# Softmax inverses through a score bank and DRAM, and a new order of the attention slot

**Trace summary.** One profiled execution on the slowest core, in us unless ns is written; L12 is line 12 of the kernel. 1 busy time (PEld: TensorE's weight loads), 2 busy tenths in 40 slices (PEclk: granted clock), 3 DMA queues, 4 the chain that ended last, 5 costly groups with the idle time before them and its releaser, 6 DMA issues.

```text
span 453.8 us, 6130 instructions; the slowest of 8 cores (448.2 to 453.8 us)
## 1 busy us (share of the span) xinstructions
PE 393.8 (87%) x1926; PEld 252.8 (56%) x1926; DVE 272.0 (60%) x643; ACT 215.5 (47%) x512; POOL 197.4 (44%) x166
## 2 busy tenths in 40 slices
PE   6986978999899898889778999869975699979997
PEld 3553656776555564555444565535544356756774
DVE  1582788558766465466555567544882335795555
ACT  3632452546547254645454565534463334435443
POOL 2327683468634354344333364423410035644552
PEclk9997998999989799999999999988998999999999
DMA  7904900000003324442334443344384300000000
GB/s 172 305 18 113 348 4 1 2 0 1 0 1 19 15 16 22 25 23 15 18 21 21 25 22 19 15 86 25 19 204 39 19 0 3 0 0 2 23 2 23
DMA packets 14703, 19.11 MB, mean 42 GB/s; under 512 B 3056, under 2 KB 12016, under 8 KB 14416
## 3 DMA queue, kind: packets, MB, share of 16 engines
q1 hardware_dynamic: 14240, 15.57, 26.2%
q0 software_dynamic: 432, 3.15, 2.4%
HBM read 10.85 MB, written 3.67 MB: 32 GB/s over the span
## 4 chain that ended last, share of the span: by engine, by line
PE 33%; SPq 13%; DVE 13%; DMA 11%; issue 5%; POOL 2%; ACT 0%; DVEq 0%; POOLq 0%; ACTq 0%
SPq L385 13%; DMA inv_bc<-inv_t 11%; PE misc_ps L709 4%; DVE neg_max L1364 3%; PE misc_ps L696 2%; PE gate_or_scores L649 2%; PE out_or_transposed L429 2%; DVE swapped L1357 2%; PE up_or_scores L649 2%; PE out_or_transposed L431 2%; PE out_or_transposed L430 2%; PE up_or_scores L429 2%; PE up_or_scores L431 2%; DVE by_cos L1356 2%; PE up_or_scores L430 1%
## 5 line engine op out<-in xcount | busy, mean ns | idle before, releaser
L1010 POOL TENSOR_TENSOR hidden_lo<-hidden,hidden_hi 128x512 fp32r<-128x512 f32 x56 | 73.2, 1307 | 87.5 <-ACT hidden_hi L874 86.7
L869 ACT ACTIVATE hidden<-gate_or_scores 128x512 f32<-128x512 f32 x63 | 37.6, 599 | 79.3 <-PE gate_or_scores L431 79.0
L1313 DVE TENSOR_TENSOR hidden<-hidden,up_or_scores 128x512 f32<-128x512 f32 x63 | 43.0, 684 | 43.7 <-PE up_or_scores L431 38.7
L1083 POOL TENSOR_TENSOR swapped<-swapped,rot_q 128x512 f32<-128x512 f32 x16 | 20.3, 1268 | 79.7 <-DVE swapped L1357 79.7
L936 ACT COPY e_cols<-out_or_transposed 128x512 f32<-128x512 f32 x32 | 18.8, 589 | 59.2 <-PE out_or_transposed L672 59.2
L874 ACT CAST hidden_hi<-hidden 128x512 fp32r<-128x512 f32 x63 | 38.7, 616 | 15.6 <-PE out_or_transposed L431 9.6
L1293 DVE TENSOR_TENSOR hidden<-hidden,weights_or_transposed 128x512 f32<-128x512 f32 x60 | 40.9, 681 | 6.5 <-PE weights_or_transposed L538 6.5
L696 PE MATMUL misc_ps<-e_cols,v 128*64 128x512 f32 (+3 forms) x256 | 38.4, 440 | 2.7 <-DVE e_cols L1373 2.7
L1386 DVE TENSOR_TENSOR stage<-misc_ps,inv_bc 128x512 f32<-128x512 f32 x16 | 11.1, 692 | 48.1 <-DMA inv_bc<-inv_t 42.7
L1083 POOL TENSOR_TENSOR swapped<-swapped,rot_k 128x512 f32<-128x512 f32 x16 | 20.5, 1282 | 38.5 <-DVE swapped L1357 17.4
L429 PE MATMUL out_or_transposed<-hidden_hi,w 128*128 128x512 f32 x68 | 36.1, 531 | 1.4 <-POOL hidden_lo L1010 1.2
(11 more groups left out here) (180 smaller groups left out, 914.6 us busy)
## 6 DMA issues: line engine op xcount, KB each, us to landing
inv_bc<-inv_t SPq DMA_DIRECT2D x128, 32.0 KB, 4.4
stage<-in_w_ffn SPq DMA_DIRECT2D x2, 768.0 KB, 12.0
stage<-in_w_attn SPq DMA_DIRECT2D x3, 512.0 KB, 5.2
w_split_scratch<-w SPq DMA_DIRECT2D x2, 768.0 KB, 11.6
w_split_scratch<-w SPq DMA_DIRECT2D x1, 1536.0 KB, 13.7
w<-w_split_scratch POOLq DMA_DIRECT2D x2, 768.0 KB, 8.4
w<-w_split_scratch POOLq DMA_DIRECT2D x1, 1536.0 KB, 13.4
stage<-in_w_ffn SPq DMA_DIRECT2D x2, 576.0 KB, 8.2
```

The costliest lines, as they stand in the source:

```text
L1010: tt(lo[:], hidden_at(k)[:], hi[:].bitcast(F32), ALU.subtract).then_inc(lo_up, 1)
L1083: tt(swapped[kind][:], swapped[kind][:], rot[kind][:, T:], ALU.mult).then_inc(sin_up, 1)
L1313: nc.vector.tensor_mul(h[:], h[:], up_ps[k % 2][:]).then_inc(up_used, 1)
```

**Timings so far.**

| what | before |
| --- | --- |
| median of 3 runs (lowest to highest) | 455.07 us (453.51 to 456.64) |
| profiled execution, its time | 455.55 us |
| its span on the slowest core (all cores) | 453.8 us (448.2 to 453.8) |
| busy TensorE / VectorE / ScalarE / GpSimd | 393.8 / 272.0 / 215.5 / 197.4 us |
| chain that ended last: TensorE, SyncE's queue, VectorE, DMA | 33%, 13%, 13%, 11% of the span |
| of it the spread of the inverses: its issues, its landing | 13%, 11% of the span |
| spread of the inverses: issues, size, issue to landing (lowest, median, highest) | 128, 32 KB, 3.1, 4.4, 5.0 us |
| VectorE idle before the products with the inverses, for DMA | 42.7 us |

**Computes.**

```python
x = x + 0.5 * ffn(layernorm(x))          # 32 routed experts (top 8) and a shared one
x = x + attn(layernorm(x))
x = x + 0.5 * ffn(layernorm(x))
...
def attn(x):                             # x [16, 512, 128], 16 heads of 64
    q, k, v = split(x @ W_qkv); q, k = rotary(q), rotary(k)
    s = where(causal, q @ k.T / 8, -1e9)
    p = softmax(s)                       # exp(s - max), each row times 1 / its sum
    return (p @ v).reshape(...) @ W_out
```

**Patch.** The inverses of pair m go, by a later transpose, into 128 columns of a score bank that the scores of group 1 leave free (the last pair's stay in `qk_ps`); the spread is one store to DRAM and two loads; `take_o` comes behind the first maxima; output burst, centring, logits and routing stand behind the block of values; steps of norms 3 and 4 move, their variances into free columns of score banks too.

```diff
+SPARE = 3 * P
...
-        var_banks = (qk_ps, qk_ps, qk_ps, misc_ps, misc_ps, qk_ps)
+        var_ps_at = [qk_ps[:, 0:SUB]] * 3 + [up_ps[1][:, SPARE:SPARE + SUB], gate_ps[1][:, SPARE:SPARE + SUB],
+                                            qk_ps[:, 0:SUB]]
...
+        inv_dram = nc.dram_tensor("inv_scratch", [4 * KB, P], F32, kind="Internal").ap()
...
+        def inv_t_bank(m):
+            return s_bank(m + 1, 1, 0)[0:2 * KB, SPARE:SPARE + P] if m + 1 < HEAD_PAIRS else qk_ps[0:2 * KB, 0:P]
...
                 def spread_inverse(m):
 
+                    rows = inv_dram[m % 2 * 2 * KB:(m % 2 + 1) * 2 * KB, :]
                     sp.wait_ge(inv_t_up, m + 1)
+                    sp.dma_start(rows, inv_t[m % 2][:]).then_inc(inv_out, 16)
+                    sp.wait_ge(inv_out, 16 * (m + 1))
                     for e in range(2):
-                        for j in range(KB):
-                            row = e * KB + j
-                            sp.dma_start(inv_bc[m % 2][e * D:(e + 1) * D, j * P:(j + 1) * P],
-                                         inv_t[m % 2][row:row + 1, :].unsqueeze(1).broadcast_to([1, D, P])).then_inc(inv_in, 16)
+                        line = rows[e * KB:(e + 1) * KB, :].rearrange("(a j) q -> a (j q)", a=1)
+                        sp.dma_start(inv_bc[m % 2][e * D:(e + 1) * D, :], line.broadcast_to([D, T])).then_inc(inv_in, 16)
...
                     b, kind, hp = r // HEADS, r % 2, r // 2 % HP
                     need(pe, proj_taken, r)
-                    if kind == 1 and r // 2 > 1:
-                        pe.wait_ge(inv_t_up, r // 2 - 1)
...
+                    if group == 1 and m > 0:
+                        inverse_t(m - 1)
+                        if m - 1 in (1, 10):
+                            var_mm(3 if m == 2 else 4)
...
                     pe.wait_ge(inv_up, m + 1)
-                    pe.wait_ge(proj_taken, min(2 * m + 5, 2 * HEAD_PAIRS))
-                    nc.tensor.transpose(qk_ps[0:2 * KB, 0:P], inv_sum[m % 2][:], ident[:]).then_inc(inv_t_ps, 1)
+                    nc.tensor.transpose(inv_t_bank(m), inv_sum[m % 2][:], ident[:]).then_inc(inv_t_ps, 1)
...
-                    inverse_t(m)
                     transposes(m, 1)
-                    in_attention(m)
                     if m + 2 < HEAD_PAIRS:
                         project(2 * (m + 2) + 1)
                     transposes(m, 2)
                     if more:
                         scores(m + 1, 1)
                     if last:
+                        inverse_t(m)
                         gate_mm(GATES_AHEAD[1])
...
                     if last:
                         up_mm(GATES_AHEAD[0])
+                        up_mm(GATES_AHEAD[1])
+                    in_attention(m)
                     transposes(m, 4)
                     if more:
                         scores(m + 1, 2)
-                    if last:
-                        up_mm(GATES_AHEAD[1])
+                    if m in (1, 10):
+                        rstd_mm(3 if m == 1 else 4)
                     transposes(m, 5)
...
                     if m == 1:
-                        pe.wait_ge(var_taken, 4)
-                    if m == 2:
                         pe.wait_ge(normed, 4)
...
                 def take_inverse(m):
+
                     dve.wait_ge(inv_t_ps, m + 1)
-                    nc.vector.tensor_copy(inv_t[m % 2][:], qk_ps[0:2 * KB, 0:P]).then_inc(inv_t_up, 1)
+                    if m + 1 < HEAD_PAIRS:
+                        dve.wait_ge(s_ps, 2 * (3 * (m + 1) + 1) + 2)
+                    nc.vector.tensor_copy(inv_t[m % 2][:], inv_t_bank(m)).then_inc(inv_t_up, 1)
...
                 def head_pair(m):
                     more = m + 1 < HEAD_PAIRS
-                    if m > 0:
-                        take_o(m - 1)
                     if m + 2 < HEAD_PAIRS:
                         take_projection(2 * (m + 2))
                     inverse(m)
+                    if more:
+                        maxima(m + 1, 0)
+                    if m > 0:
+                        take_o(m - 1)
...
+                    if m + 2 < HEAD_PAIRS:
+                        take_projection(2 * (m + 2) + 1)
+                    take_inverse(m)
+                    if m in (1, 10):
+                        take_var(3 if m == 1 else 4)
+                    if more:
+                        maxima(m + 1, 1)
```

More of the change, by code:

```diff
@@ L326, in program @@
         av_ps, o_up = sem("av_ps"), sem("o_up")
-        inv_up, inv_in = sem("inv_up"), sem("inv_in")
+        inv_up, inv_out, inv_in = sem("inv_up"), sem("inv_out"), sem("inv_in")
         inv_t_ps, inv_t_up = sem("inv_t_ps"), sem("inv_t_up")
@@ L452, in var_mm @@
                     pe.wait_ge(squared, n + 1)
-                    if var_banks[n] is norm_ps[n]:
+                    if n == 1:
                         pe.wait_ge(centered, n + 1)
-                    if n == 3:
-                        pe.wait_ge(o_up, 1)
                     for j in range(SUB):
-                        last = nc.tensor.matmul(var_banks[n][:, j:j + 1], sq[:, j * P:(j + 1) * P], mean_col[:],
+                        last = nc.tensor.matmul(var_ps_at[n][:, j:j + 1], sq[:, j * P:(j + 1) * P], mean_col[:],
                                                 start=True, stop=True)
@@ L466, in rstd_mm @@
                     if n in (3, 4):
-                        pe.wait_ge(o_up, 2 if n == 3 else 10)
+                        pe.wait_ge(o_up, 1 if n == 3 else 10)
                     nc.tensor.matmul(norm_ps[n][:], ones[:], diag[:].rearrange("p j t -> p (j t)"),
@@ L729, in in_attention @@
                         center_mm(3)
-                    if m == 1:
-                        var_mm(3)
-                    if m == 2:
-                        rstd_mm(3)
                     if m % BURST == 0 and m > 0:
@@ L737, in in_attention @@
                         center_mm(4)
-                    if m == 10:
-                        rstd_mm(4)
                     if m == 11:
@@ L767, in head_pair @@
                         values(V_LEAD + m, qk_ps)
-                    if m == 9:
-                        var_mm(4)
                     if last:
                         up_mm(GATES_AHEAD[0])
+                        up_mm(GATES_AHEAD[1])
+                    in_attention(m)
                     transposes(m, 4)
@@ L787, in head_pair @@
                     if m == 9:
-                        pe.wait_ge(var_taken, 5)
+                        pe.wait_ge(centered, 5)
                     if m == 10:
@@ L943, in head_pair @@
                     more, last = m + 1 < HEAD_PAIRS, m == HEAD_PAIRS - 1
-                    if m == 3:
+                    if m == 2:
                         xn_high(3)
@@ L951, in head_pair @@
                         exps(m + 1, 0)
+                    take_unit(m, 2)
+                    take_unit(m, 3)
+                    if more:
+                        exps(m + 1, 1)
+                    if V_LEAD + m < V_CHUNKS:
+                        take_values(V_LEAD + m, qk_ps)
                     if m == 0:
@@ L957, in head_pair @@
                         take_w_t(2)
-                    take_unit(m, 2)
-                    take_unit(m, 3)
                     if more:
-                        exps(m + 1, 1)
-                    if V_LEAD + m < V_CHUNKS:
-                        take_values(V_LEAD + m, qk_ps)
+                        exps(m + 1, 2)
                     if m == 11:
                         act_of_logits(2)
-                    if more:
-                        exps(m + 1, 2)
                     if last:
@@ L1101, in head_pair @@
                         bring_back(2)
+                        scores_of(2)
                     if m == 14:
@@ L1105, in head_pair @@
                         bring_back(1)
+                    if m == HEAD_PAIRS - 1:
                         mask_groups(2)
@@ L1108, in head_pair @@
                         rotate(2 * (m + 2))
+                    if m in (1, 10):
+                        rstd_step(3 if m == 1 else 4)
+                        diag_step(3 if m == 1 else 4)
+                    if m + 2 < HEAD_PAIRS:
                         rotate(2 * (m + 2) + 1)
[L1110 to L1117, removed]
                 nc.gpsimd.memset(mean_col[:], 1.0 / P).then_inc(filled, 1)
@@ L1149, in take_var @@
                     dve.wait_ge(var_ps, n + 1)
-                    nc.vector.tensor_scalar_add(var[:], var_banks[n][:, 0:SUB], EPS).then_inc(var_taken, 1)
+                    nc.vector.tensor_scalar_add(var[:], var_ps_at[n], EPS).then_inc(var_taken, 1)
                 def scale(n):
@@ L1380, in take_inverse @@
                     dve.wait_ge(inv_t_ps, m + 1)
-                    nc.vector.tensor_copy(inv_t[m % 2][:], qk_ps[0:2 * KB, 0:P]).then_inc(inv_t_up, 1)
+                    if m + 1 < HEAD_PAIRS:
+                        dve.wait_ge(s_ps, 2 * (3 * (m + 1) + 1) + 2)
+                    nc.vector.tensor_copy(inv_t[m % 2][:], inv_t_bank(m)).then_inc(inv_t_up, 1)
```

(25 more changed lines are left out.)

**Outcome.** The kernel now needs 6.3% less time.

The changed kernel takes 426.81 us, median of 4 runs (425.27 to 427.46); the kernel before, on the same chip, 455.81 us. The ratio is 0.937 with a 95% interval of 0.932 to 0.941: 29 us, or 6.3%, less. The profiled execution took 426.45 us.

The account below looks back on a forecast made before the run. The prediction took the inverses' loop, 13.3 us a slot, to pace most attention slots, with TensorE's 10.5 us as floor. Eleven slots saving 18 to 31 us, less 2 us for norms, gave about 23 us: 432 us, range 422 to 447.

Parts of the forecast that it names:

- the way of the inverses: Most attention slots: 13.3 us from copy to copy, 5.8 us until the last spread is issued, 4.03 us until it lands.
- the two landings: Store and loads through DRAM: 4.03 us for either leg, making the loop 11.7 us; a 4 KB store should land sooner.
- the last slots: Attention slots not set apart in the forecast, which counted 11 slots saving 1.6 to 2.8 us each, 18 to 31 us.
- what moving the product would bring: Attention slots: product goes behind the first maxima, so first projection and inverse no longer wait for it; no separate size given.
- the slots with the output burst: Three attention slots, said to be filled by TensorE already, so no saving was counted there.
- the norm steps: Slots 1 and 10: norm steps drawn together into one slot may give back 2 us.
- The way to a slower time: Both DRAM legs land in some 5.0 us, issues stretch to 1.31 us: loop about 14 us, kernel 463 us; slower chance 0.05.

**Why the prediction was right, and where its terms were off.**

It forecast 432 us (422 to 447), faster, because a loop paced most attention slots: copy of the inverses, eight issues, landing, product, next projection, next copy. The measured 426.8 us lie inside the range.

- **The cause** was the one named: the way of the inverses. It fell from 10.1 to some 5 us, and the slots from 13.3 to TensorE's own 10.7 us. The kernel before with the new spread alone took 426.9 us (ratio 0.936, 0.935 to 0.938), as much as the full change; with the old spread put back into the changed kernel it was 449.9 us.
- **Mis-sized: the two landings.** The forecast took 4.03 us for each of the two legs through DRAM, which made a loop of 11.7 us, still longer than TensorE's work. The store takes 1.3 us and the later load 2.9 us, so the loop left the path altogether. Slots 3, 6 and 7 saved 2.6 to 2.7 us each (from one start of TensorE's `attend`, the product with v, to the next), near the upper end of the 1.6 to 2.8 us forecast. With 2.8 us in each of the 11 slots counted, less 2 us for the norms, the forecast would have been 29 us, just what was measured. That this agrees so well is in part chance, as the gain is spread otherwise: on the slowest cores 19.4 us up to the 12th `attend` and 10.2 us from there to the last product, with 2.2 us lost ahead of the first and 1.7 us gained behind the last. The low price of the loads has a cause that was not seen: about half of the old spread's cost was its source. The kernel before took 441.4 us with its eight issues reading DRAM, behind a store, and 457.4 us beside it with eight reading SBUF.
- **Missed: the last slots.** They were counted like the others. From the 12th `attend` to the last product the kernel before took 62.8 us on its slowest core (56.0 to 62.8 on all eight), with the new spread alone 48.8 us (48.0 to 49.1), with the whole change 52.6 us (49.4 to 55.6). Before, VectorE's products waited 16.3 us for the spread in these slots, beside the transfers that bring weights back. TensorE's clock fell there too: the granted clock was 0.78 from 302.0 to 317.8 us, a stretch with a wait of 4.0 us, and 1.00 in the same slot of the changed kernel (281.3 to 294.6 us).
- **Wrong: what moving the product would bring.** It was put down as a gain that the first projection and the inverse no longer wait for the product. With the inverses in time there is nothing to wait for: in the old order with the new spread VectorE's products waited only for TensorE's sums. The new order does take another wait out of the slots, that of the second projection for `qk_ps`: 10.71 against 11.79 us. So it is 3.7 us ahead at the 12th `attend` (131.2 against 134.9 us), although its norm steps make slots 1 and 10 about 13.1 us long against 11.8. Behind that it loses 3.8 us (52.6 against 48.8 us); in the last slot the routing stands behind a late product, and with the routing moved ahead of it the stretch took 49.5 us.
- **Right in the sum, wrong in the place: the slots with the output burst.** The forecast had them filled by TensorE, with nothing to gain. TensorE did wait in them: 1.9, 1.8 and 4.0 us before, for the inverses of the row sums. The first of them in the kernel before, between two `attend`:

```profile
187.32 2.37 PE L696 MATMUL misc_ps<-e_cols,v 128*64 128x512 f32 x16
...
194.12 0.27 PE L681 MATMUL qk_ps<-ident,inv_sum 128*8 128x128 f32 x1 [1.92 <-DVE inv_sum L1377]
...
203.27 2.37 PE L696 MATMUL misc_ps<-e_cols,v 128*64 128x512 f32 x16
```

  The first two took 15.95 and 15.83 us before and 14.13 us after. The slots behind them saved only 1.1 and 1.0 us, so that a burst slot and the one behind it together saved 2.9 and 2.7 us, as much as one ordinary slot; to count nothing for the burst slot itself left the sum right.
- **Nearly right: the norm steps**, priced at 2 us, cost 2 x 1.35 us against the same slots of the old order with the new spread. The chain of the changed kernel in slot 1 shows them one behind the other, between TensorE's work:

```profile
156.73 1.02 POOL rstd L995
...
157.83 1.05 POOL diag L999
...
158.92 1.14 PE misc_ps L473 x2
...
160.08 0.70 DVE xn L1155
```

- **The way to a slower time**, both landings near 5 us with issues of 1.31 us, was added up wrongly: 5.0 twice, 1.31 three times and the 0.2, 1.33 and 0.6 us of copy, projection and product are about 16 us and not 14, which over 11 slots would be some 485 us and not 463. Nor are 5.0 us the slowest landing before: that is the slowest from 196 to 222 us; in the whole trace it is 6.7 us, and the fastest 2.9 us. It came about only in part: in the last slot the store took 4.2 us beside the weights' transfers. In ordinary slots there are nearly 4 us to spare between landing and product.

**What to carry to other kernels.**

Where a small result goes round through DMA to come back in the next turn, add up the whole loop, issue by issue, and set it against the busiest engine's work in that turn; when the loop is the longer one, shortening it is worth the difference in every turn, and reordering around it is worth little, here 6 us of 29 with the old spread. A round trip through DRAM with few wide issues can beat many direct ones. The Trainium skill (DMA: Bandwidth & Descriptors, section Rules for kernel authors) says to coalesce many small transfers into one large one; the runs agree, with 441.4 us for eight loads of 32 KB and 426.9 us for two of 128 KB, nearly all of it in the slots in which the weights are brought back. Once such a loop is off the path, look at the slots that differ from the rest: there the next wait shows.

**What the runs showed of the hardware.**

Packets of 512 bytes that read one SBUF row again and again cost far more than packets of the same size out of DRAM. From 205 to 285 us the queue's 3846 packets took 41.4% of 16 engines' 80 us with the source in SBUF, 0.138 us each; 3904 took 8.2%, 0.027 us each, with the source in DRAM. With eight issues on both sides it is the same: 3721 packets took 37.6%, 0.129 us each, in the kernel before, and 4415 took 8.6%, 0.025 us each, out of DRAM. Whether the one row or SBUF as such is the reason was not tried. The Trainium skill (DMA: Bandwidth & Descriptors, section Why small descriptors are slow) says that transfers from SBUF to SBUF are spared the penalty of small descriptors. Here the packets from SBUF to SBUF were the dear ones; as no run read SBUF in larger packets, it is not shown that their size is the reason.

A store of 4 KB took 1.2 to 1.3 us from issue to the semaphore in ordinary slots and 4.2 us beside the transfers of the weights. Not every long one stands beside them: the store issued at 275.63 us in the changed kernel took 2.9 us, and the weights were asked for at 278.11 us.

In the changed kernel TensorE was busy 2.05 of the 5.5 us before 325.5 us, and the granted clock was 0.53 from 327.0 to 331.5 us, near the lower of its two levels (1.2 and 2.4 GHz): the last `attend` took 4.43 us. With the last routing steps moved ahead of the last slot's product TensorE's wait for the routing weights was 0.4 us in place of 3.5, the clock was 1.00 from 325.3 to 327.6 us and the same work took 2.37 us.
